# Routing of a two-expert layer spread over other expert steps, with the softmax of two taken by Tanh

## What was changed

It acts on the feed-forward layer's first nine steps and the last work ahead of them.

- The weights of the two chosen experts were e^(l2 - l1), raised by GpSimd, then five VectorE instructions: add one, reciprocal, two selections, a product. Now VectorE forms `margin = lsub - lsecond / 2` for all eight experts and `chosen` = 0.5 where the rank is under 2, ScalarE takes Tanh of the margin, and VectorE forms `(tanh + 1) * chosen` in one instruction.
- VectorE's routing stands one step later in its queue (logits behind step 4, ranks 5, margins 6), and the last instruction stands ahead of `hidden(8)` in step 7. TensorE's gate matmuls follow `second(1)` and not `second(0)`; the logits' transposes follow `second(2)`; the weights' transpose stands ahead of `second(6)`, and before it stood behind `second(7)`.
- For the second half of the tokens, ScalarE's copies (`residual`, `first_sum`, `ffn_input`) and VectorE's `statistics2`, `norm` and `x_low` stand one step later, behind step 0's `hidden` and rounding; TensorE's `residual` and `normed2` transposes also move one step back.
- GpSimd adds up expert 1's first half behind `low(3, 0)`, and before it did so ahead of it.

```diff
--- before.py
+++ after.py
@@ -327,15 +326,11 @@
             nc.gpsimd.tensor_tensor(ldiff[:, :, :, :], logit[:, :, :].unsqueeze(2).to_broadcast([P, NT, E, E]),
                                     logit[:, :, :].unsqueeze(3).to_broadcast([P, NT, E, E]), ALU.subtract)\
                 .then_inc(s_ldiff, 1)
-            pool.wait_ge(s_second, 1)
-            nc.gpsimd.tensor_tensor(pexp[:, :], con[:, C_EULER:C_EULER + 1].to_broadcast([P, NT]), lsecond[:, :],
-                                    ALU.pow).then_inc(s_pexp, 1)
-
             low(2, 0)
             low(2, 1)
             add_up(0, 0)
+            low(3, 0)
             add_up(1, 0)
-            low(3, 0)
             add_up(0, 1)
             low(3, 1)
             add_up(1, 1)
...
@@ -466,17 +461,19 @@
             first_sum(0)
             attended(1)
             ffn_input(0)
-            residual(T2_BANK, t2, 1, 1, s_t2)
 
             def silu(k):
                 act.wait_ge(s_h, k + 1)
                 nc.scalar.activation(sil[:, k % 2, :], ps[:, FIRST[0] + k % 2, :], ACT.Silu).then_inc(s_sil, 1)
 
+            def rounded(k):
+                act.wait_ge(s_hid, k + 1)
+                nc.scalar.copy(hhi[:, k % RING, :], hid[:, k % RING, :]).then_inc(s_hhi, 1)
+
             def step(k):
                 if k + 1 < ALL:
                     silu(k + 1)
-                act.wait_ge(s_hid, k + 1)
-                nc.scalar.copy(hhi[:, k % RING, :], hid[:, k % RING, :]).then_inc(s_hhi, 1)
+                rounded(k)
                 if k == HEAD - 5:
                     high(2, 0)
                 if k == HEAD - 2:
...
@@ -491,16 +488,23 @@
 
             act.wait_ge(s_wexp[1], 16)
             silu(0)
+            rounded(0)
+            silu(1)
+            residual(T2_BANK, t2, 1, 1, s_t2)
+            step(1)
             first_sum(1)
-            step(0)
+            step(2)
             ffn_input(1)
-            for k in range(1, ALL):
+            for k in range(3, ALL):
                 step(k)
-                if k == 2:
+                if k == 3:
                     for hf in range(NH):
                         act.wait_ge(s_gT, hf + 1)
                         nc.scalar.copy(logitT[:, cols(hf)], ps[0:E, GATE[hf], :]).then_inc(s_gTc, 1)
-                if k == 7:
+                if k == 6:
+                    act.wait_ge(s_margin, 1)
+                    nc.scalar.activation(tanhs[:, :, :], margin[:, :, :], ACT.Tanh).then_inc(s_tanh, 1)
+                if k == 8:
                     act.wait_ge(s_tpc, 1)
                     nc.scalar.copy(combT[:, :], ps[0:NT * E, GATE[1], 0:P]).then_inc(s_combT, 1)
 
...
@@ -662,7 +666,6 @@
             divide1(1)
             norm(t2, 0, 1, s_t2)
             x_low(0)
-            statistics2(1)
 
 
             count = [0]
...
@@ -687,22 +690,18 @@
                                              tie.unsqueeze(1).to_broadcast([P, NT, E * E]), ALU.is_gt))
                 link(nc.vector.tensor_reduce(rank[:, :, :], beats[:, :, :, :], AX_X, ALU.add))
 
-            def seconds():
+            def margins():
                 link(nc.vector.scalar_tensor_tensor(psel[:, :, :], rank[:, :, :], 1.5, lsub[:, :, :],
                                                     ALU.is_lt, ALU.mult))
-                nc.vector.tensor_reduce(lsecond[:, :], psel[:, :, :], AX_X, ALU.add).then_inc(s_second, 1)
+                link(nc.vector.tensor_reduce(lsecond[:, :], psel[:, :, :], AX_X, ALU.add))
+                nc.vector.scalar_tensor_tensor(margin[:, :, :], lsecond[:, :].unsqueeze(2).to_broadcast([P, NT, E]),
+                                               -0.5, lsub[:, :, :], ALU.mult, ALU.add).then_inc(s_margin, 1)
+                link(nc.vector.tensor_scalar(chosen[:, :, :], rank[:, :, :], 1.5, 0.5, ALU.is_lt, ALU.mult))
 
             def combine():
-                dve.wait_ge(s_pexp, 1)
-                link(nc.vector.tensor_scalar(ptot[:, :], pexp[:, :], 1.0, None, ALU.add))
-                link(nc.vector.reciprocal(prec[:, :], ptot[:, :]))
-                link(nc.vector.scalar_tensor_tensor(psel[:, :, :], rank[:, :, :], 1.5,
-                                                    pexp[:, :].unsqueeze(2).to_broadcast([P, NT, E]),
-                                                    ALU.is_lt, ALU.mult))
-                link(nc.vector.scalar_tensor_tensor(psel[:, :, :], rank[:, :, :], 0.5, psel[:, :, :],
-                                                    ALU.is_lt, ALU.max))
-                nc.vector.tensor_tensor(comb[:, :, :].rearrange("p e t -> p t e"), psel[:, :, :],
-                                        prec[:, :].unsqueeze(2).to_broadcast([P, NT, E]), ALU.mult).then_inc(s_comb, 1)
+                dve.wait_ge(s_tanh, 1)
+                nc.vector.scalar_tensor_tensor(comb[:, :, :].rearrange("p e t -> p t e"), tanhs[:, :, :], 1.0,
+                                               chosen[:, :, :], ALU.add, ALU.mult).then_inc(s_comb, 1)
 
             def hidden(k):
                 dve.wait_ge(s_sil, k + 1)
...
@@ -729,22 +728,25 @@
             WEIGH.update({ALL - 6: (E - 2, 0), ALL - 4: (E - 2, 1), ALL - 1: (E - 1, 0)})
 
             hidden(0)
+            statistics2(1)
+            low_hidden(0)
+            hidden(1)
             norm(t2, 1, 1, s_t2)
-            hidden(1)
-            low_hidden(0)
+            hidden(2)
+            low_hidden(1)
             x_low(1)
-            for k in range(1, ALL):
+            for k in range(2, ALL):
+                if k == 7:
+                    combine()
                 if k + 1 < ALL:
                     hidden(k + 1)
                 low_hidden(k)
-                if k == 3:
+                if k == 4:
                     logits()
-                if k == 4:
+                if k == 5:
                     ranks()
-                if k == 5:
-                    seconds()
                 if k == 6:
-                    combine()
+                    margins()
                 if k in WEIGH:
                     weigh(*WEIGH[k])
             weigh(E - 1, 1)
...
@@ -1019,31 +1021,32 @@
             first(0)
             pe.wait_ge(s_acc0, 1)
             first(1)
+            first(2)
             residual(1)
-            first(2)
+            first(LAG)
             normed2(1)
-            first(LAG)
             second(0)
-            pe.wait_ge(s_glo, 1)
-            pe.wait_ge(s_xlo, NH)
-            pe.wait_ge(s_acc0, NH)
-            for hf in range(NH):
-                split_mm(ps[0:E, GATE[hf], :], ghi[:, :], glo[:, :], xhi[:, cols(hf)], xlo[:, cols(hf)], True, True)\
-                    .then_inc(s_gT, 1)
             for k in range(1, ALL):
                 if k + LAG < ALL:
                     first(k + LAG)
-                if k == 3:
+                if k == 6:
+                    pe.wait_ge(s_comb, 1)
+                    nc.tensor.transpose(ps[0:NT * E, GATE[1], 0:P], comb[:, :, :].rearrange("p e t -> p (e t)"),
+                                        ident).then_inc(s_tpc, 1)
+                second(k)
+                if k == 1:
+                    pe.wait_ge(s_glo, 1)
+                    pe.wait_ge(s_xlo, NH)
+                    pe.wait_ge(s_acc0, NH)
+                    for hf in range(NH):
+                        split_mm(ps[0:E, GATE[hf], :], ghi[:, :], glo[:, :], xhi[:, cols(hf)], xlo[:, cols(hf)],
+                                 True, True).then_inc(s_gT, 1)
+                if k == 2:
                     pe.wait_ge(s_gTc, NH)
                     for t in range(NT):
                         last = nc.tensor.transpose(ps[:, GATE[0], t * E:(t + 1) * E], logitT[:, t * P:(t + 1) * P],
                                                    ident[0:E, 0:E])
                     last.then_inc(s_gate, 1)
-                second(k)
-                if k == 7:
-                    pe.wait_ge(s_comb, 1)
-                    nc.tensor.transpose(ps[0:NT * E, GATE[1], 0:P], comb[:, :, :].rearrange("p e t -> p (e t)"),
-                                        ident).then_inc(s_tpc, 1)
 
 
 def kernel(x, L0_conv_w_qkv, L0_conv_w_dw, L0_conv_w_pw, L0_conv_w_proj, L1_attn_W_qkv, L1_attn_W_out,
...
@@ -1091,7 +1094,6 @@
     con[:, C_M16:C_M16 + C] = np.kron(np.eye(HEADS1), np.ones((DIM1, DIM1)))
     con[:, C_H16:C_H16 + HEADS1] = np.kron(np.eye(HEADS1), np.ones((DIM1, 1)))
     con[:, C_TIE:C_TIE + E * E] = -np.tril(np.ones((E, E)), -1).reshape(-1) * float(np.finfo(np.float32).tiny)
-    con[:, C_EULER] = np.e
     arrays["consts_d"] = con
     arrays = {n: np.ascontiguousarray(a) for n, a in arrays.items()}
```

More of the change, by code:

```diff
@@ L51 @@
 C_ID, C_M8, C_H8, C_M16, C_H16, C_TIE = 0, C, 2 * C, 2 * C + HEADS0, 3 * C + HEADS0, 3 * C + HEADS0 + HEADS1
-C_EULER = C_TIE + E * E
-C_END = C_EULER + 1
+C_END = C_TIE + E * E
 def experts_half(experts, half):
@@ L125, in build @@
         lsecond = sb("lsecond", [P, NT])
-        pexp = sb("pexp", [P, NT])
         psel = sb("psel", [P, NT, E])
-        ptot = sb("ptot", [P, NT])
-        prec = sb("prec", [P, NT])
```

(7 more changed lines are left out.)

## The computation

```python
t = t + _L1_ffn_ref(_ln_t(t), gate_w, w1, w3, w2)

def _L1_ffn_ref(x, gate_w, w1, w3, w2):
    xf = x.reshape(-1, D)                      # 1024 tokens of 128 channels
    gate_logits = xf @ gate_w.T
    weights, indices = jax.lax.top_k(gate_logits, 2)
    weights = jax.nn.softmax(weights, axis=-1)
    combine = jnp.zeros((N, E)).at[jnp.arange(N)[:, None], indices].add(weights)
    out = jnp.zeros_like(xf)
    for e in range(8):
        h = silu(xf @ w1[e].T) * (xf @ w3[e].T)    # 384 hidden channels
        out = out + combine[:, e:e + 1] * (h @ w2[e].T)
```

## Where the time went without the edit

| | |
|---|---|
| median of 3 runs | 199.97 us (199.28 to 200.37) |
| profiled execution, its own time | 199.71 us |
| span of its records | 197.9 us |
| TensorE busy | 180.8 us (91%) |
| VectorE busy | 154.0 us (78%) |
| ScalarE busy | 91.7 us (46%) |
| GpSimd busy | 60.4 us (31%) |
| chain that ended last, share of TensorE | 74% |
| chain that ended last, share of VectorE | 14% |

### Profiler output for the unedited kernel

How to read it: one execution, slowest core, us unless ns; L and a number is a source line. 1 busy time by engine, 2 the same in 40 slices (tenths; PEclk the granted TensorE clock), 3 DMA queues, 4 the chain that set the end, 5 groups by cost and what they waited for, 6 DMA issues and landing times.

```text
span 197.9 us, 3681 instructions
## 1 busy us (share of the span) xinstructions
PE 180.8 (91%) x1545; PEld 136.2 (69%) x1545; DVE 154.0 (78%) x245; ACT 91.7 (46%) x163; POOL 60.4 (31%) x47
## 2 busy tenths in 40 slices
PE   7979999998998898899886699899999999999990
PEld 6435566657987677676664488688888788888860
DVE  0899999998656959485497569786788787887984
ACT  3270280006232536466332485456656656565450
POOL 8000000009304402100124037930575245642322
PEclk9999999999999999999999999999999999999998
DMA  5799200000000000000000050410020020200202
GB/s 192 227 420 417 126 3 3 3 3 3 0 0 5 0 0 0 0 5 0 0 0 0 17 205 0 147 67 0 0 109 0 0 106 0 106 3 0 108 0 106
DMA packets 3840, 11.79 MB, mean 60 GB/s; under 512 B 944, under 2 KB 1904, under 8 KB 3568
## 3 DMA queue, kind: packets, MB, share of 16 engines
q1 hardware_dynamic: 3536, 11.10, 15.0%
q10 hardware_dynamic: 288, 0.46, 0.6%
HBM read 11.00 MB, written 0.56 MB: 58 GB/s over the span
## 4 chain that ended last, share of the span: by engine, by line
PE 74%; DVE 14%; POOL 5%; ACT 3%; issue 2%; DVEq 0%; POOLq 0%
PE ps L758 70%; DVE q L709 3%; POOL acc L310 2%; PE ps L769 2%; DVE hlo L714 1%; DVE tn L560 1%; POOL wlo L290 1%; ACT att0T L473 1%; DVE yc L722 1%; PE ps L835 1%; DVE comb L704 1%; PE ps L789 1%; DVE bn L548 1%; POOL pexp L331 1%; DVE acc L753 1%
## 5 line engine op out<-in xcount | busy, mean ns | idle before, releaser
L709 DVE TENSOR_TENSOR q<-ps,att0T 128x512 f32<-128x512 f32 x48 | 33.1, 689 | 19.0 <-ACT att0T L473 19.0
L473 ACT ACTIVATE att0T<-ps 128x512 f32<-128x512 f32 x48 | 28.7, 598 | 36.1 <-PE ps L758 36.1
L758 PE MATMUL ps<-xhi,whi 128*128 128x512 f32 x96 | 38.5, 401 | 6.1 <-DVE q L709 5.6
L290 POOL TENSOR_TENSOR wlo<-exp_sb,whi 128x768 fp32r<-128x768 f32 (+1 forms) x16 | 27.5, 1725 | 51.7 <-DVE dacc L627 39.7
L714 DVE TENSOR_TENSOR hlo<-q,hhi 128x512 fp32r<-128x512 f32 x48 | 42.2, 880 | 0.1
L758 PE MATMUL ps<-xlo,whi 128*128 128x512 f32 x96 | 38.0, 396 | 0.0
L758 PE MATMUL ps<-xhi,wlo 128*128 128x512 f32 x96 | 38.0, 395 | 0.0
L627 DVE SCALAR_TENSOR_TENSOR dacc<-qpad,dwq_sb,dacc 128x1120 f32<-128x1120 f32 x24 | 33.2, 1385 | 0.8
L310 POOL TENSOR_TENSOR acc<-acc,yc 128x512 f32<-128x512 f32 x15 | 19.8, 1321 | 38.0 <-DVE yc L722 38.0
L479 ACT CAST hhi<-q 128x512 fp32r<-128x512 f32 x48 | 29.4, 613 | 3.2 <-DVE q L709 3.2
L758 PE MATMUL ps<-img,cw 32*32 32x512 f32 x800 | 28.2, 608 | 1.5 <-ACT img L357 1.2
(11 more groups left out here) (136 smaller groups left out, 200.5 us busy)
## 6 DMA issues: line engine op xcount, KB each, us to landing
exp_sb<-experts_d SPq DMA_DIRECT2D x2, 2304.0 KB, 13.6
att<-comb_d SPq DMA_DIRECT2D x8, 512.0 KB, 3.5
xT_sb<-x_tok_d SPq DMA_DIRECT2D x1, 512.0 KB, 5.6
out_d<-acc SPq DMA_DIRECT2D x2, 256.0 KB, 2.1
x_sb<-x_d SPq DMA_DIRECT2D x1, 256.0 KB, 3.3
x_sb<-x_d ACTq DMA_DIRECT2D x1, 256.0 KB, 3.7
con<-consts_d SPq DMA_DIRECT2D x1, 236.5 KB, 3.6
wqkv_sb<-w_qkv_d ACTq DMA_DIRECT2D x1, 192.0 KB, 3.5
```

What stands on the lines that cost most here:

```text
L290: nc.gpsimd.tensor_tensor(wlo[:, e % 2, at], exp_sb[:, e, at], f32(whi[:, e % 2, at]), ALU.subtract).then_inc(s_wlo, 1)
L473: nc.scalar.activation(sil[:, k % 2, :], ps[:, FIRST[0] + k % 2, :], ACT.Silu).then_inc(s_sil, 1)
L709: nc.vector.tensor_tensor(hid[:, k % RING, :], ps[:, FIRST[1] + k % 2, :], sil[:, k % 2, :], ALU.mult)\
L758: return nc.tensor.matmul(dst, lhsT, rhs, start=start, stop=stop)
```

## Measured

Change in run time: -3.0%.

The changed kernel takes 193.99 us (median of 4 runs, 193.55 to 194.26), against 199.89 us for the kernel before beside it. The ratio is 0.970, with a 95% interval of 0.967 to 0.974: 5.9 us, or 3.0%, faster. The profiled execution took 194.01 us, with a span of 192.2 us.

What follows compares the result with a forecast made beforehand. From 82 us on TensorE was taken to bound the kernel. Gains of about 5.0 and 0.7 us, less 0.7 and 0.3 us, made 5.7 - 1.0 = 4.7 us, giving 195.3 us, range 193.8 to 197.8.

Steps and rivals of the forecast that it cites:

- The gap of 1.72 us ahead of `first(10)`: Ahead of `first(10)`: GpSimd's power (1.65 us) and the last weight instruction (1.91 us) hold VectorE, so TensorE idles 1.72 us.
- The places: Routing pieces enter VectorE's queue once input should be there; the late weights' transpose had cost 1.57 us before `first(11)`.
- The four early gaps: TensorE's four early waits for hidden products close, each also saving a pipeline drain and refill: about 5.0 us gained.
- The last gap: TensorE's 0.82 us wait, from VectorE waiting for GpSimd's sums; the earlier expert-3 low part gains about 0.7 us.
- The opening: Second half's statistics stand between `hidden(0)` and `hidden(1)`, and TensorE's transposes no longer fill a wait: about 0.7 us lost.
- The weights' return from DRAM: The weights have a microsecond less to come back from DRAM: 0.3 us allowed as loss.
- The strongest way to end slower: Two Tanh table loads (1.28 us each), margins a step (2.1 us) late, last gap stays: 200.7 us; slower had chance 0.04.

## Looking back

### Why the prediction was right, and where its steps missed

The prediction was 195.3 us with a range of 193.8 to 197.8; 193.99 us was measured, 1.3 us less than forecast. The way and the place of the gain were right: TensorE's gaps among the first expert steps closed, and as TensorE bounds everything behind them the gain stayed to the end. The main cause of the outcome is that TensorE no longer stands still for hidden products held up by the routing and by GpSimd's sums: 5.6 us in six waits became 0.4 us in two, of a gain of 5.9 us.

- **The gap of 1.72 us ahead of `first(10)`.** The prediction put it down to the power (1.65 us) and the long last weight instruction (1.91 us), as the length of a chain that the change shortens. This is the step that missed in its cause. With GpSimd's low part of the next weights made to wait, and all the old instructions kept, that instruction took 0.28 us and the gap was gone, though VectorE still stood 0.55 us for the power: 1.6 of the 1.91 us were VectorE being held by GpSimd's 1.81 us instruction beside it. That run took 199.68 us, as the granted clock fell behind a later gap, so it shows the cause and not its worth. Tanh closes the gap because the weights are ready before that instruction starts (104.25 against 105.68 us in the changed kernel); with Tanh alone in the old places the kernel took 197.88 us, 2.2 us better. That the gap closed as forecast is in part luck, as the instruction that made it was not in the account.
- **The places.** The prediction had the late transpose and ScalarE's copy of it as the cause of the 1.57 us gap ahead of `first(11)`, and for the gaps of 0.54 and 0.76 us only that the routing holds the queues; in the kernel before VectorE stood 2.85 us for the transposed logits ahead of the first of them, and was still late by the ranks at the second. With Tanh alone all of those stayed; with the new places, the old arithmetic and GpSimd's instruction held they went, and the kernel took 196.16 us (4.0 us better). The 2.2 and 4.0 us are not two parts of the 5.9 us: the 1.72 us gap is gone in both, and the second run has a wait of 1.77 us at the weights' transpose in its place. The moves were not run one by one, so which of them closed which gap is argued from the traces. With the new places alone and nothing held it took 199.46 us: VectorE was held again, TensorE itself waited 3.36 us for the weights at the transpose, and the granted clock was 0.50 behind it.
- **The four early gaps, put at 5.0 us with their refills.** They gave 5.5 us, by the start of `first(11)` less the opening. The records list 4.6 us of idling; the rest is put down to what each gap costs beyond it. Ahead of `first(7)` in the kernel before, matmuls start at 97.78, 98.72 and 99.05 us, where 0.23 us apart would be two distances of 0.46 us: 0.81 us lost for 0.54 us listed. The other three lose 0.26 us each beyond what is listed, by the same count. With a quarter of a microsecond for each of four gaps the term should have been some 0.5 us larger.
- **The last gap, put at 0.7 us.** The wait itself fell by 0.67 us, from 0.82 to 0.15 us; the stretch it lies in got 0.82 us shorter, of which 0.11 us is the end of the refill behind the gap at `first(11)`. It came back at 0.87 us (194.92 us in all) when the order of GpSimd's sums alone was undone. VectorE still waits 1.28 us for a sum in the changed kernel, as before; what changed is when the sum ends, which was 0.7 us later with the old order put back.
- **The opening, put at a loss of 0.7 us.** It lost 0.55 us up to the first matmul of `second(0)`; with that part put back the profile was 0.67 us shorter and the kernel took 193.59 us.
- **The weights' return from DRAM, put at 0.3 us.** It cost nothing: VectorE's first product with them starts as soon as the instruction ahead of it has ended (112.86 us).
- **The strongest way to end slower** had two table loads for Tanh and margins a step late. No load stands round the Tanh, which took 0.26 us; ScalarE did stand 2.07 us for its margin, as forecast; VectorE idled 0.43 us for Tanh and the silu behind it, and TensorE for neither.

By the profiles the terms are 5.5 + 0.8 - 0.55 = 5.8 us, where the forecast had 5.0 + 0.7 - 0.7 - 0.3 = 4.7 us.

### What to carry to other kernels

When a small instruction takes long, look at what the engine beside it did in that very stretch before shortening the chain: its length on the page may be another engine's. A gap of TensorE can cost more than the idle time that is listed (here some 0.26 us more for each). Moving a short piece of side work a step later in a queue pays if its input is there when the queue comes to it: the new places alone took 199.46 us, and 196.16 us once GpSimd no longer held up the weights. Judge each part of such a change from its own stretch: here one part, the opening, cost 0.57 us on its own stretch.

### What the runs showed of the hardware

VectorE was held by GpSimd to the end of GpSimd's instruction. With the new places and the old arithmetic an addition on 128x8 took 1.76 us, ending at 107.75 us beside a GpSimd subtraction that ended at 107.72 us, where it takes 0.17 us alone; in the kernel before a 128x64 product took 1.91 us where it takes 0.28 us alone. The hidden product, which reads PSUM and one SBUF tile, kept its 0.69 us in the changed kernel though it began inside such a subtraction, and the `low_hidden` behind it, with two SBUF inputs, took 1.34 us and not 0.68 us:

```profile
105.68 1.85 POOL L289 TENSOR_TENSOR wlo<-exp_sb,whi 128x768 fp32r<-128x768 f32 x1 [6.49 <-ACT whi L356]
...
106.13 0.69 DVE L708 TENSOR_TENSOR q<-ps,att0T 128x512 f32<-128x512 f32 x1 [0.45 <-ACT att0T L467]
106.74 1.34 DVE L713 TENSOR_TENSOR hlo<-q,hhi 128x512 fp32r<-128x512 f32 x1
```

The Trainium skill's page "SBUF — State Buffer", section "SBUF: two separate sides", tells of a port pair that GpSimd shares with VectorE's instructions of a two-port mode, or of two SBUF inputs against a GpSimd instruction that reads SBUF; whichever starts first holds it for the whole instruction. The instructions with two SBUF inputs here and the hidden product agree with it, as the subtraction reads SBUF. The addition has one tensor input; whether it ran in a two-port mode no trace here shows.

TensorE's granted clock fell to the lower of its two levels (1.2 GHz of 2.4) behind a wait of 3.36 us, with matmuls 0.43 us apart for 5.7 us. It also fell behind a wait of 1.57 us in the kernel before with GpSimd's instruction held, but not behind waits of 1.72 and 1.57 us in the profile of the kernel before, nor behind 1.77 us in the new places. With GpSimd's instruction held in the kernel before, the mean clock was 0.988 or less in five of ten executions and 0.993 or more in the others. What decides it stays open.
